# The last block's 704 columns in two pieces, an output projection begun early, and new orders on all engines

### Which function is being tuned?

```python
x = x + gamma * attend_rows(layernorm(x), ctx, ctx)               # block 1: heads of 8 rows, 256 x 256 scores
y = layernorm(x)                                                  # block 2: 16 experts of 128, top 4, and one shared
x = x + sum(cw[e] * (silu(y @ wg[e].T) * (y @ wu[e].T)) @ wd[e].T for e in experts)
z = layernorm(x)                                                  # block 3: heads of 32 columns, 64 x 64 scores
x = x + einsum('oi,bin->bon', Wo, z - attend_columns(Wq z, Wk ctx, Wv ctx))
def bitlinear(x, w):                                              # block 4: 704 hidden columns
    xn = x * rsqrt(mean(x * x) + eps)
    s = 127 / max(abs(xn));  xq = clip(round(xn * s), -128, 127) / s
    return xq @ ternary(w).T
v = layernorm(x)
x = x + bitlinear(silu(bitlinear(v, w1)) * bitlinear(v, w2), w3)
```

### What was edited?

1. The tail of the last block works in two pieces. Sum of squares and maximum are taken of each half of 352 columns as it becomes ready; rounding, the transposes, the copies to SBUF and the last projection go by 384 and 320 columns. In unit 3 each transpose and projection waits for its own piece alone. The mean over 704 is folded into other constants (ROOT).
2. In unit 3 `Wo (z - a)` is no longer one projection of a difference: `Wo z` goes to PSUM in step 3C9 while the attention runs, and step 3C8 accumulates `Wo a`. The minus sign is in the product that writes `a`.
3. All five orders are new. `keep_warm` steps fall from 136 to 24 in unit 0 and from 60 to 14 in unit 3. The first expert group stands directly behind 2H0 on TensorE, and the last block of units 0 and 1 ends later: 0D25, 1D24 and 1D25 stand behind unit 3's experts.
4. The semaphore of the fetched rows is split into one per buffer.

```diff
"PE": """
-    0W108 0W109 0W110 0W111 0W112 0W113 0W114 0W115 0W116 0R1 0W117 0W118 2H0 1M0 0W119 0W120 0W121 0W122 0R3
-    0W123 0W124 0W125 0W126 0W127 2H2 0W128 0W129 0W130 0W131 0W132 0W133 0W134 0E0 0E1 0T0 1X0 0W135 0Z0 0E2
...
-    3V2 3X6 2T5 2Z1 3C2 2E6 0D14 3V3 1C10 2Z2 2Z3 2E7 2T6 2Z4 2Z5 2T7 0D24 2Z6 2Z7 0D25 2E8 3R1 1D11 3W0 3W1 3R3
-    2T8 3E0 2Z8 3E1 3T0 1D12 1D14 3T1 3E2 2C3 3E3 2C4 3T2 3Z0 3Z1 3E4 3T3 2C6 3E5 2C7 3T4 3Z2 3E6 3T5 2C10 3Z3
-    3T6 3E7 3E8 2D11 3Z4 3T7 3T8 3Z5 1D24 3Z6 3Z7 3Z8 1D25 2D12 3W2 2D14 3W3 3C3 3W4 3W5 3C4 3W6 3W7 3W8 3W9
-    3W10 3W11 3W12 3W13 3W14 3C6 2D24 3C7 3W15 2D25 3W16 3C10 3W17 3W18 3W19 3W20 3W21 3W22 3W23 3W24 3W25 3W26
-    3W27 3W28 3W29 3W30 3W31 3D11 3W32 3W33 3D12 3D14 3W34 3W35 3W36 3W37 3W38 3W39 3W40 3W41 3W42 3W43 3W44
-    3W45 3W46 3W47 3W48 3W49 3W50 3W51 3W52 3W53 3W54 3W55 3D24 3W56 3W57 3W58 3W59 3D25
...
+    0X6 0W11 0V2 1H0 0V3 1H2 0W12 0G0 0W13 2K0 0W14 1H4 0W15 0W16 0W17 0W18 0W19 0W20 1H6 0W21 0R1 0R3 1M0 2H0
+    0E0 0E1 1X0 0T0 0W22 0W23 0S0 0T1 1X2 1V0 0E2 1X4 0E3 0T2 0Z0 2H2 0Z1 0E4 2H4 0T3 0Z2 0E5 2H6 0Z3 0T4 1V1
...
+    2Z0 3X4 2E4 2T3 2Z1 3V1 3X6 2E5 1C3 3V2 3V3 2Z2 2T4 1C4 2E6 2Z3 2Z4 1C6 2T5 3C2 1C7 2Z5 2T6 2E7 2E8 3R1 2Z6
+    2T7 3R3 2T8 3E0 3E1 2Z7 2Z8 3T0 3T1 3E2 3E3 3Z0 3T2 1C10 0D24 3T3 3E4 3E5 2C3 3Z1 3T4 2C4 3E6 3Z2 3T5 2C6
+    3E7 2C7 3T6 1D11 3Z3 2C10 1D12 3E8 1D14 3Z4 3T7 3Z5 3T8 3Z6 3Z7 3Z8 2D11 2D12 3W0 3W1 3C3 2D14 3C4 3W2 3W3
+    3W4 3W5 0D25 3C6 3C7 3C9 3C8 1D24 3W6 2D24 3W7 1D25 3W8 3D11 3D12 3D14 2D25 3W9 3W10 3W11 3W12 3W13 3D24
+    3D25
...
-                if k == 16:
-                    act.wait_ge(hc_ready.sem, hc_ready.at(u, 1))
-                    act.activation(qv[p], hid[p], ACT.Square, accum_out=rs[p][:, 1, 0:1]).then_inc(ss_ready.sem, 1)
+                if k in (16, 28):
+                    half = int(k == 28)
+                    piece = slice(half * HC, (half + 1) * HC)
+                    act.wait_ge(hc_ready.sem, hc_ready.at(u, half))
+                    act.activation(qv[p][:, piece], hid[p][:, piece], ACT.Square,
+                                   accum_out=rs[p][:, 1, half:half + 1]).then_inc(ss_ready.sem, 1)
                 if k == 24:
-                    act.wait_ge(hbt_ready.sem, hbt_ready.at(u))
-                    src = score_buffer(u, "D", 24)[:, 0, 0:HK * P // 2].bitcast(BF16)
-                    act.copy(hbT[p][0:HR, HK - 1, :], src[0:HR, (HK - 1) * P:HK * P])
-                    act.copy(hbT[p][:, 0:HK - 1, :].rearrange("p a b -> p (a b)"), src[:, 0:(HK - 1) * P])\
-                       .then_inc(hbt_copied.sem, 1)
+                    for i, (a, b) in enumerate(((0, HA), (HA, HK - 1))):
+                        src = score_buffer(u, "D", 24)[:, i, 0:HA * P // 2].bitcast(BF16)
+                        act.wait_ge(hbt_ready.sem, hbt_ready.at(u, i))
+                        if i == 1:
...
-                    dve.tensor_tensor(av[p].rearrange("p (h n) -> p h n", h=NH1),
-                                      srec[p][:, :].unsqueeze(2).to_broadcast([P, NH1, NW]),
-                                      sums[:, :, 0:NW], ALU.mult).then_inc(av_read.sem, 1)
+                    out, each = (av[p].rearrange("p (h n) -> p h n", h=NH1),
+                                 srec[p][:, :].unsqueeze(2).to_broadcast([P, NH1, NW]))
+                    if u < NU - 1:
+                        ins = dve.tensor_tensor(out, each, sums[:, :, 0:NW], ALU.mult)
+                    else:
+                        ins = dve.scalar_tensor_tensor(out, each, -1.0, sums[:, :, 0:NW], ALU.mult, ALU.mult)
+                    ins.then_inc(av_read.sem, 1)
...
-
-            def quantise(which, u, step, src, n, dst, ready):
-                p = u % 2
+            def magnitude(u, src, dst):
+                return chain.mark(dve.tensor_reduce(dst, src, AX.X, ALU.max, apply_absolute_value=True))
...
                 if k == 16:
+                    dve.wait_ge(hc_ready.sem, hc_ready.at(u, 0))
+                    first_max[u] = magnitude(u, hid[p][:, 0:HC], hid[p][:, HID:HID + 1])
+                if k == 28:
                     dve.wait_ge(hc_ready.sem, hc_ready.at(u, 1))
-                    magnitude(1, u, hid[p])
+                    dve.wait_ge(chain.sem, first_max[u])
+                    last[u] = magnitude(u, hid[p][:, HC:HID + 1], column(1, u, 3))
                 if k == 17:
-                    dve.wait_ge(ss_ready.sem, ss_ready.at(u))
-                    dve.tensor_scalar(column(1, u, 1), column(1, u, 0), 1.0 / HID, RMS_EPS, ALU.mult, ALU.add)\
+                    dve.wait_ge(ss_ready.sem, ss_ready.at(u, 1))
+                    dve.scalar_tensor_tensor(column(1, u, 7), column(1, u, 0), RMS_EPS, column(1, u, 1), ALU.add, ALU.add)\
                        .then_inc(ms_ready.sem, 1)
-                if 18 <= k <= 22:
+                if k in (18, 19, 20, 21, 22, 26, 27):
                     if k == 18:
                         dve.wait_ge(rms_ready.sem, rms_ready.at(u))
-                    quantise(1, u, k - 18, hid[p], HID, hb[p], hb_ready)
+                    piece = slice(HA * P, HID) if k > 22 else slice(0, HA * P)
+                    quantise(1, u, k - 18 if k <= 22 else k - 23, hid[p][:, piece], qv[p][:, piece], hb[p][:, piece],
+                             hb_ready)
                 if k == 23:
                     dve.wait_ge(chain.sem, scaled[u])
-                    last[u] = chain.mark(dve.tensor_scalar(column(1, u, 6), column(1, u, 4), 1.0 / 127.0,
-                                                           wmean[:, 2:3], ALU.mult, ALU.mult))
+                    out_scaled[u] = chain.mark(dve.tensor_scalar(column(1, u, 6), column(1, u, 4), ROOT / 127.0,
+                                                                 wmean[:, 2:3], ALU.mult, ALU.mult))
                 if k == 25:
-                    dve.wait_ge(chain.sem, last[u])
+                    dve.wait_ge(chain.sem, out_scaled[u])
...
+                if k == 9:
+                    pe.wait_ge(z_ready.sem, z_ready.at(u))
+                    pe.matmul(Y[:, 0:L], proj[:, 2, :], z[p][:, :], start=True, stop=False)
                 if k == 10:
                     dst = score_turn(u, "C", 10)
                     pe.wait_ge(u_ready.sem, u_ready.at(u))
                     pe.matmul(dst[:, 0, 0:L], proj[:, 2, :], av[p], start=True, stop=True).then_inc(o_ready.sem, 1)
+                if k == 8:
+                    pe.wait_ge(av_read.sem, av_read.at(u))
+                    pe.matmul(Y[:, 0:L], proj[:, 2, :], av[p], start=False, stop=True).then_inc(o_ready.sem, 1)
...
-                    turned = dst[:, 0, 0:HK * P // 2].bitcast(BF16)
+                    if u < NU - 1:
+                        pe.wait_ge(hb_ready.sem, hb_ready.at(u, 1))
+                    for i, chunks in enumerate((range(HA), range(HA, HK))):
+                        if u == NU - 1:
+                            pe.wait_ge(hb_ready.sem, hb_ready.at(u, i))
+                        for c in chunks:
+                            n = P if c < HK - 1 else HR
+                            turned = dst[0:n, i, 0:HA * P // 2].bitcast(BF16)
+                            ins = pe.transpose(turned[:, (c - i * HA) * P:(c - i * HA + 1) * P], hb[p][:, c * P:c * P + n], ident_bf[:, :])
+                        ins.then_inc(hbt_ready.sem, 1)
+                if k == 25:
+                    if u < NU - 1:
+                        pe.wait_ge(hbt_copied.sem, hbt_copied.at(u, 1))
                     for c in range(HK):
-                        n = P if c < HK - 1 else HR
-                        ins = pe.transpose(turned[0:n, c * P:(c + 1) * P], hb[p][:, c * P:c * P + n], ident_bf[:, :])
-                    ins.then_inc(hbt_ready.sem, 1)
-                if k == 25:
-                    pe.wait_ge(hbt_copied.sem, hbt_copied.at(u))
-                    for c in range(HK):
+                        if u == NU - 1 and c == 0:
+                            pe.wait_ge(hbt_copied.sem, hbt_copied.at(u, 0))
+                        if u == NU - 1 and c == HA:
+                            pe.wait_ge(hbt_copied.sem, hbt_copied.at(u, 1))
                         n = P if c < HK - 1 else HR
                         ins = pe.matmul(dst[:, 0, 0:L], hbT[p][0:n, c, :], w3q[0:n, c, :], start=(c == 0),
                                         stop=(c == HK - 1))
```

More of the change, by code:

```diff
@@ L50 @@
     "SP": """
-    0N0 2N0 0N1 1N0 0L3 1N1 0I0 0I1 2N1 3N1 3N0 0L1 0L0 0L9 0L2 0L4 0L5 2A2 0L6 0L7 0L8 3A2 2A3 2P0 0L10 0L11
-    3A3 1M0 2M0 3P0 1G0 2G0 3M0 3G0 0D25 1D25 2D25 3D25
+    0N0 0N1 1N1 2N0 0L2 1N0 0L0 0L1 0I1 0L3 2N1 0L9 0L4 3N0 0L6 0L5 0L7 0L8 2A2 2A3 0I0 3N1 2P0 0L10 0L11 1M0
+    3A2 2M0 3A3 1G0 3P0 2G0 3M0 3G0 0D25 1D25 2D25 3D25
     """,
     "POOL": """
-    0I0 0A0 0I1 0I2 0I3 0U0 0U1 1A0 2A0 3A0 0U2 0U3 0U4 0U5 0U6 0U7 0U8 0R0 1R0 0C0 2R0 0D2 1C0 0D17 1D2 3R0 2C0
-    1D17 2D2 3C0 2D17 3D2 3D17
+    0I0 0A0 0I1 0I2 1A0 0I3 2A0 0U0 0U1 0U2 0U3 0U4 0U5 0U6 0U7 0U8 3A0 0R0 0C0 1R0 2R0 0D2 1C0 0D17 3R0 2C0 1D2
```

(100 more changed lines are left out.)

13 lines of the change are left out of this document (7 added, 6 removed).

### What does the profiler show before the change?

How to read it: one execution, slowest core, us unless ns; L and a number is a source line. 1 busy time by engine, 2 the same in 40 slices (tenths; PEclk the granted TensorE clock), 3 DMA queues, 4 the chain that set the end, 5 groups by cost and what they waited for, 6 DMA issues and landing times. The chain is left out here.

```text
span 245.9 us, 4533 instructions; the slowest of 8 cores (240.1 to 245.9 us)
## 1 busy us (share of the span) xinstructions
PE 222.0 (90%) x1678; PEld 170.9 (69%) x1678; DVE 167.5 (68%) x439; ACT 110.2 (45%) x220; POOL 38.8 (16%) x43
## 2 busy tenths in 40 slices
...
GB/s 144 151 330 331 210 191 238 128 147 330 100 0 3 0 0 141 37 0 40 7 0 4 0 0 9 0 0 3 40 23 5 0 3 0 3 21 0 24 0 21
...
## 3 DMA queue, kind: packets, MB, share of 16 engines
...
...
## 5 line engine op out<-in xcount | busy, mean ns | idle before, releaser
L1265 PE MATMUL GU<-wgu_h,yT_split 128*128 128x512 f32 (+1 forms) x144 | 53.4, 417 | 0.8 <-DVE yT_split L908 0.4
L1114 PE MATMUL Y<-ones 128*128 128x128 f32 x272 | 41.2, 307 | 1.1 <-DVE ones L774 1.1
L1114 PEld LDWEIGHTS Y<-ones 128*128 128x128 f32 x272 | 37.5, 217 | 3.8 <-issue 1.5
L1285 PE MATMUL Y<-wd,work 128*128 128x256 f32 x136 | 35.0, 388 | 0.1
L1265 PEld LDWEIGHTS GU<-wgu_h,yT_split 128*128 128x128 f32 x144 | 27.8, 196 | 8.0 <-issue 1.5
L647 ACT ACTIVATE E<-S 128x1024 f32<-128x1024 f32 x30 | 29.5, 1025 | 8.7 <-PE S L1192 7.6
L684 ACT ACTIVATE work<-GU 128x256 f32<-128x256 f32 (+1 forms) x36 | 13.4, 372 | 40.9 <-PE GU L1265 40.9
L856 DVE TENSOR_REDUCE mneg<-S 128x4 f32<-128x1024 f32 x23 | 27.5, 1217 | 2.3 <-PE GU L1162 1.7
L933 DVE SCALAR_TENSOR_TENSOR work<-work,GU 128x256 f32<-128x256 f32 (+1 forms) x36 | 14.4, 402 | 21.2 <-ACT work L684 21.0
L1265 PE MATMUL GU<-wgu_l,yT_split 128*128 128x512 f32 (+1 forms) x72 | 28.0, 389 | 0.0
L1285 PEld LDWEIGHTS Y<-wd,work 128*128 128x128 f32 x136 | 24.2, 190 | 4.4 <-ACT work L693 0.7
...
## 6 DMA issues: line engine op xcount, KB each, us to landing
...
```

Of the source, the lines that this page charges most:

```text
L1114: pe.matmul(idle, ones[:, :], ones[:, :], start=True, stop=True)
L1265: ins = pe.matmul(GU[m % 2][:, 0:width], b[:, c, :], a[:, at:at + width], start=(i == 0), stop=(i == len(parts) - 1))
L1285: ins = pe.matmul(Y[:, 0:L], hT[m % 3][:, i * P:(i + 1) * P], wd[:, e, :], start=(e == 0), stop=(e == NX - 1))
```

### How fast was the old version?

| what | value |
|---|---|
| time, median of 2 runs | 246.83 us (246.70 to 246.95) |
| profiled execution | 247.68 us, span of its slowest core (3) 245.9 us |
| spans of the 8 cores | 242.6, 244.2, 240.1, 245.9, 242.3, 241.1, 241.0, 245.3 us |
| mean granted TensorE clock of the cores, as a share of full speed | 0.986, 0.972, 0.993, 0.958, 0.986, 0.986, 0.993, 0.972 |
| core 3 busy: TensorE, VectorE, ScalarE, GpSimd | 222.0, 167.5, 110.2, 38.8 us |
| of TensorE: matmuls of ones into Y (unit 0), into OD (unit 3) | 272 records, 41.2 us; 120 records, 15.7 us |

### What was predicted before the run?

TensorE, nearly always busy from the first expert group on, was taken to set the end, with a long chain after it; 246.8 - 5 (front) - 1 (middle) - 1.6 (tail) + 2 (clock) = 241.2 us, range 236.5 to 245.5.

### Faster or slower?

Run time went down by 8.1%.

The changed kernel takes 226.25 us (median of 11 runs, 225.50 to 226.75); the kernel before took 247.28 us beside it (median of 10, 244.05 to 250.36). The ratio is 0.919, with a 95% interval of 0.916 to 0.923: 8% faster. "Beside" names the kernel before, measured in the same session. The profiled execution of the changed kernel took 226.35 us; the spans of the 8 cores are 220.0 to 224.4 us, against 240.1 to 245.9 us before.

The account below looks back on a forecast made before the run.

Parts of the forecast that it names:

- The middle: Dense stretch of expert matmuls, TensorE nearly always busy: work moving out gives 2 us, less 1 us for VectorE steps.
- the steps that move out: Last projections of units 0 and 1 and unit 1's transposes leave the dense stretch for gaps of the tail: 2 us.
- The front: Ahead of the first expert group: matmuls of ones removed, group put before unit 2's second pair of scores; 5 us.
- The tail: After the experts: half of squaring, copy and projection overlap, 1.2 us; output projection begun early, about 0.4 us.
- The clock: With few ones, TensorE often at half clock before the experts, at the dense stretch's start and in the tail: 2 us lost.
- The way to the other side: Half clock through much of start, first expert groups and tail on all cores returns over 7.6 us: 248 us.

### Why the direction was right and the size was wrong

The forecast was 241.2 us with a range of 236.5 to 245.5 us; measured are 226.25 us, a gain of 21 us where 5.6 were forecast.

**Main cause.** The new orders on all engines, together with the far fewer matmuls of ones (the filler that keeps TensorE's clock up; 38 steps are left of 196), made the kernel faster; the code of the last block did not by itself. With all of the new code and the old orders the kernel took 249.5 us beside 248.2 us for the kernel before. With the old orders and few ones it took 251.2 us, and with the new orders and all 196 ones, put where the few stand, 250.8 us: either half alone gains nothing, both together give 226.25 us. The middle is the exception: its gain came with the new orders and all ones too (100.1 us for the experts of units 1 to 3). The new orders with the old code were not tried, so what the code adds inside them is open. By stretches, core against core: 8.7 us up to the first expert matmul (68.9 to 60.2), 10.5 us over the experts of units 1 to 3 (109.5 to 99.0), 2.4 us in the tail.

**The step that failed: the middle, the experts of units 1 to 3.** I held that TensorE is nearly always busy there, so that only work that moves out shortens it, and forecast 1 us. It gave 10.5 us. TensorE's list does bound the middle, but I put its holes and its lost clock at nothing. The kernel before had 8.4 us of these 109.5 us without a matmul, and a mean clock of 0.92 in the first 42.9, after a wait of 2.51 us for unit 1's normalised input. The changed list has other units' work in those places: 2.7 us are empty, and the clock is 1.00. The sizes come from core 0 of the kernel before, which had the same wait and a clock of 1.00 and took 107.1 us, 8.9 us of them empty. Against it the slowest core lost 2.4 us by its clock; filled holes give 6.2 us; and 1.9 us are less busy time, about what I had counted for the steps that move out. The middle is 109.5 to 115.0 us on the slowest core of each of the five profiles with the old lists there and 99.0 to 102.9 us in each of the three with the new ones, whatever front or ones were ahead of it. All three have the new code, but with the old lists it didn't shorten the middle (110.4 us). With the old front, all but one of its matmuls of ones, and only the rest in the new order the kernel took 237.9 us beside 250.5 us.

**The front, 5 us forecast, 8.7 us measured: mechanism right, term too small.** I priced the two runs of ones of 2.48 and 3.35 us. But everything between the ready operand (58.42 us) and the first expert matmul (68.88 us) stood there by order: a third run of ones of 1.92 us, the router, and unit 2's first and second pair of scores, the first after a wait for fetched rows. After the change that distance is 0.9 us. Over the eight cores it was 5.7 to 10.5 us before, longest where the mean clock up to the first expert was lowest (0.90) and 5.7 to 6.5 us on the three cores with a mean of 1.00. It takes both parts. With fewer ones in the old order the distance was still 5.5 to 5.8 us on every core, and the first expert started at 66.6 us. With all ones in the new order it was 0.6 us, but the operand was ready only at 75.0 us and the first expert started at 75.6 us.

**What I didn't see: an advance is kept only while all lists agree.** With the new order up to the first expert and the old one behind it, the 8.7 us were gone 47 us later, and the kernel took 248.4 us beside 248.2 us. The first group's transpose waited until 68.8 us for a VectorE step that the old list had behind unit 2's maxima. Of the 8.8 us by which unit 0's experts grew, 4.6 us were time without a matmul; the other 4.2 us were longer busy time, with a granted clock of 0.50 in the first 5 us. With the new order through unit 0 it took 244.6 us beside 250.5 us; unit 1 grew from 42.9 to 48.3 us, in part by work that moved there. So the parts don't simply add, which I had expected of them.

**The tail, 1.6 us less forecast, 2.4 us measured.** I had 1.2 us from the last block in two pieces and 0.4 us from the output projection begun early. The last block went from 17.4 to 16.2 us, as forecast, the column attention ahead of it from 12.3 to 11.0 us. Neither came by the code alone: with the new code and the old orders they took 17.2 and 12.7 us, and the tail stayed at 29.8 us. There 1.16 us of ones stood between the transposes and the last projection, which started 1.95 us after the first transpose instead of 1.03 us. How much of the 2.4 us the two pieces give within the new orders was not tried.

**The clock, 2 us charged.** The half clock came as feared. Up to the first expert the mean is 0.70 to 0.80 on seven cores of the changed kernel and 0.91 on the slowest, where it was 0.90 to 1.00 before; it is 0.93 to 0.97 in unit 0's experts and 0.84 to 0.92 in the last block of the tail. Unit 0's experts take 37.9 to 38.6 us there, and 35.7 to 35.9 us on six of the eight cores when the old front with its ones runs ahead. That front has also done one more pair of scores, so 2 to 3 us is an upper bound for what the clock costs in this stretch. What it costs in the front was not separated. Where the lists have no other work to offer there is a price: with few ones in the old orders the tail took 2.0 us more at a clock of 0.71. And in the middle, where I had only counted losses, the change gave clock back, 0.92 to 1.00 on the slowest core.

The way to the other side, the clock at half in the front, the first groups and the tail, did happen in part and did not decide: the kernel gained 21 us with it, where I had counted 7.6 us of savings before the clock.
